# Axial attention over 256 columns: a new order of the odd column, of GpSimd's work and of one transpose

### What does this kernel compute?

```python
x = x + attention(group_norm(x, 32 groups), ...)    # x: (1, 256 s, 256 i, 256 c), float32

def attention(m, msa_mask, ln_w, ln_b, wq, wk, wv, wg, bg, wo, bo):   # 8 heads of 32
    m_norm = (m - mean(m)) * rsqrt(var(m) + 1e-5) * ln_w + ln_b       # over c
    q, k, v = heads(m_norm @ wq.T), heads(m_norm @ wk.T), heads(m_norm @ wv.T)
    gate = sigmoid(heads(m_norm @ wg.T + bg))
    # q, k, v, gate are times the mask; for each column i and head: 256 x 256 logits over s
    logits = where(pair_mask, q @ k.T / sqrt(32), -1e9)
    o = softmax(logits) @ v * gate * mask
    return o @ wo.T + bo
```

### What does the change do?

GpSimd's order within a pair changes: the normalisation of the previous pair's even column moves from the end of the pair to the beginning of the next, with the reciprocal standard deviations (`make_rstd`) between its two parts; the input's scale and shift stand together before the odd column's key additions; the residual addition comes last. `make_z` becomes four operations with two scalars per partition each. On TensorE the odd column starts with the transposes of z, the output projection and the q and k projections move one place ahead, and in the even column the transpose of the maxima comes after the output projection. ScalarE's and VectorE's orders follow. SyncE loads the row sums after the first of four key blocks, and `run_sm` waits for the other three at the second unit.

```diff
@@ sync
                 if left >= 1:
-                    stack_k(pair + 1, 1 - par, (0, 1))
+                    stack_k(pair + 1, 1 - par, (0,))
                 if not first:
                     load_rsum(2 * pair - 1, 1)
                 if left >= 1:
-                    stack_k(pair + 1, 1 - par, (2, 3))
+                    stack_k(pair + 1, 1 - par, (1, 2, 3))
@@ gpsimd
-            def make_z(pair):
+            def make_rstd(pair):
                 pool.wait_ge(s_row_stats, pair + 1)
                 nc.gpsimd.tensor_tensor(row_rstd[:, :], row_mv[:, :, 1], ln_eps[:, :], ALU.add).then_inc(s_row_rstd, 1)
                 pool.wait_ge(s_row_rstd, 2 * pair + 1)
                 nc.gpsimd.tensor_tensor(row_rstd[:, :], row_rstd[:, :], minus_half[:, :], ALU.pow)\
                          .then_inc(s_row_rstd, 1)
+
+            def make_z(pair):
+
+                for r in range(NQ * 2):
+                    last = nc.gpsimd.tensor_scalar(xn[:, r, :], xn[:, r, :], row_mv[:, r, 0:1], row_rstd[:, r:r + 1],
+                                                   ALU.subtract, ALU.mult)
+                last.then_inc(s_z, 1)
+
+            def carry_rstd(pair):
                 pool.wait_ge(s_row_rstd, 2 * pair + 2)
-                rows = [P, NQ * 2, C]
-                nc.gpsimd.tensor_tensor(xn[:, :, :], xn[:, :, :], row_mv[:, :, 0:1].to_broadcast(rows), ALU.subtract)\
-                         .then_inc(s_z, 1)
-                pool.wait_ge(s_z, 2 * pair + 1)
-                nc.gpsimd.tensor_tensor(xn[:, :, :], xn[:, :, :], row_rstd[:, :].unsqueeze(2).to_broadcast(rows), ALU.mult)\
-                         .then_inc(s_z, 1)
+                nc.gpsimd.tensor_tensor(pool_carrier[:, :], minus_half[:, 0:1], minus_half[:, 0:1], ALU.mult)
...
             def body(pair, half, par, first, left):
+                if not first:
+                    normalise(2 * pair - 2, 0)
+                if left >= 2:
+                    make_rstd(pair + 2)
+                    if first:
+                        carry_rstd(pair + 2)
+                    else:
+
+                        pool.wait_ge(s_row_rstd, 2 * (pair + 2) + 2)
+                if not first:
+                    og_lo(2 * pair - 2, 0)
                 if left >= 2:
                     make_z(pair + 2)
                 add_keys(2 * pair, 0)
...
                 if not first:
                     normalise(2 * pair - 1, 1)
                     og_lo(2 * pair - 1, 1)
-                add_bo(pair, half, par)
-
-                add_keys(2 * pair + 1, 0)
+
                 if left >= 3:
                     scale_x(pair + 3)
+                    shift_x(pair + 3)
+                add_keys(2 * pair + 1, 0)
                 add_keys(2 * pair + 1, 1)
-                if left >= 3:
-                    shift_x(pair + 3)
-                normalise(2 * pair, 0)
-                og_lo(2 * pair, 0)
+                add_bo(pair, half, par)
...
@@ scalar, odd column
+                if left >= 2:
+                    drain_hi("zt", 0, pair + 2, par)
                 exps(c, 0)
-                if left >= 2:
-                    drain_hi("zt", 0, pair + 2, par)
-                exps(c, 1)
                 if left >= 2:
                     drain_hi("zt", 1, pair + 2, par)
                 store_rsum(c - 1, 0)
+                exps(c, 1)
+                if left >= 2:
+                    drain_hi("q", 0, pair + 2, par)
                 exps(c, 2)
...
@@ vector, odd column
                 reciprocal(c - 1)
+                if left >= 2:
+                    drain("zt", 0, pair + 2, par)
                 if left >= 1:
                     maxes(c + 1, 0)
                 if left >= 2:
-                    drain("zt", 0, pair + 2, par)
+                    drain("zt", 1, pair + 2, par)
                 if left >= 1:
                     maxes(c + 1, 1)
-                if left >= 2:
-                    drain("zt", 1, pair + 2, par)
                 if not first:
                     drain("out", 1, pair - 1, 1 - par)
                 if left >= 1:
                     maxes(c + 1, 2)
+                if left >= 2:
+                    drain("q", 0, pair + 2, par)
+                if left >= 1:
+                    maxes(c + 1, 3)
                 gate(c - 1, 0, pair, par)
...
@@ tensor
-                    pe.wait_ge(s_z, 2 * at + 2)
+                    pe.wait_ge(s_z, at + 1)
...
-                    for g in ((0,), (1,), (2, 3), ())[unit]:
+                    for g in ((0,), (1, 2, 3), (), ())[unit]:
...
+                if not first:
+                    run_job("out", 0, pair, -1, par)
                 run_shift(c + 1)
-                if not first:
-                    run_job("out", 0, pair, -1, par)
                 run_weighted(c, 0, pair, par)
                 run_sums(c, True)
 
                 c = 2 * pair + 1
                 next_half = half if par == 0 else half + 1
-                run_st(c, 1, par, 0)
-                if left >= 1:
-                    run_sm(c + 1, 0, next_half, 1 - par, 0)
                 if left >= 2:
                     run_job("zt", 0, pair, 2, par)
                     run_job("zt", 1, pair, 2, par)
+                if left >= 1:
+                    run_sm(c + 1, 0, next_half, 1 - par, 0)
+                run_st(c, 1, par, 0)
+                if not first:
+                    run_job("out", 1, pair, -1, par)
                 run_st(c, 1, par, 1)
                 if left >= 1:
                     run_sm(c + 1, 0, next_half, 1 - par, 1)
-                if not first:
-                    run_job("out", 1, pair, -1, par)
-                for unit in (2, 3):
-                    if left >= 1:
-                        run_sm(c + 1, 0, next_half, 1 - par, unit)
-                    run_st(c, 1, par, unit)
-                    if left >= 2:
-                        run_job("q", unit - 2, pair, 2, par)
+                if left >= 2:
+                    run_job("q", 0, pair, 2, par)
+                if left >= 1:
+                    run_sm(c + 1, 0, next_half, 1 - par, 2)
+                run_st(c, 1, par, 2)
+                if left >= 2:
+                    run_job("q", 1, pair, 2, par)
+                if left >= 1:
+                    run_sm(c + 1, 0, next_half, 1 - par, 3)
+                run_st(c, 1, par, 3)
+                if left >= 2:
+                    run_job("k", 0, pair, 2, par)
                 if left >= 1:
                     run_shift(c + 1)
-                if left >= 2:
-                    run_job("k", 0, pair, 2, par)
                 run_weighted(c, 1, pair, par)
```

More of the change, by code:

```diff
@@ L66, in build_msa @@
         minus_half = sb("minus_half", [P, 4])
+        pool_carrier = sb("pool_carrier", [P, 1])
         ln_eps = sb("ln_eps", [P, 4])
@@ L400, in add_keys @@
                          .then_inc(s_key_sums, 1)
[L402 to L405, removed]
+            for pair in range(2):
+                affine(pair)
+                make_rstd(pair)
+                carry_rstd(pair)
+                make_z(pair)
             affine(2)
             def body(pair, half, par, first, left):
+                if not first:
[8 more added lines that the diff above has]
+                    og_lo(2 * pair - 2, 0)
                 if left >= 2:
@@ L415, in body @@
                     og_lo(2 * pair - 1, 1)
-                add_bo(pair, half, par)
-                add_keys(2 * pair + 1, 0)
                 if left >= 3:
                     scale_x(pair + 3)
+                    shift_x(pair + 3)
+                add_keys(2 * pair + 1, 0)
                 add_keys(2 * pair + 1, 1)
-                if left >= 3:
-                    shift_x(pair + 3)
-                normalise(2 * pair, 0)
-                og_lo(2 * pair, 0)
+                add_bo(pair, half, par)
             over_pairs(pool, body)
+            normalise(LAST - 1, 0)
+            og_lo(LAST - 1, 0)
             normalise(LAST, 1)
@@ L500, in body @@
                 c = 2 * pair + 1
-                exps(c, 0)
                 if left >= 2:
                     drain_hi("zt", 0, pair + 2, par)
-                exps(c, 1)
+                exps(c, 0)
                 if left >= 2:
@@ L507, in body @@
                 store_rsum(c - 1, 0)
+                exps(c, 1)
+                if left >= 2:
+                    drain_hi("q", 0, pair + 2, par)
                 exps(c, 2)
                 if left >= 2:
-                    drain_hi("q", 0, pair + 2, par)
+                    drain_hi("q", 1, pair + 2, par)
                 exps(c, 3)
                 if left >= 2:
-                    drain_hi("q", 1, pair + 2, par)
+                    drain_hi("k", 0, pair + 2, par)
                 if left >= 1:
                     send_shift(c + 1, 0, 1 - par)
-                if left >= 2:
-                    drain_hi("k", 0, pair + 2, par)
                 og_hi(c - 1, 0)
@@ L716, in body @@
                     maxes(c + 1, 2)
-                gate(c - 1, 0, pair, par)
```

(7 more changed lines are left out.)

### What does the profiler show before the change?

How to read it: one execution, slowest core, us unless ns; L and a number is a source line. 1 busy time by engine, 2 the same in 40 slices (tenths; PEclk the granted TensorE clock), 3 DMA queues, 4 the chain that set the end, 5 groups by cost and what they waited for, 6 DMA issues and landing times.

```text
span 4230.5 us, 105520 instructions
## 1 busy us (share of the span) xinstructions
PE 3866.6 (91%) x36896; PEld 3226.7 (76%) x36896; DVE 3157.8 (75%) x6351; ACT 1822.5 (43%) x2305; POOL 3409.4 (81%) x1937
## 2 busy tenths in 40 slices
PE   0039999999999999999999999999999999999997
PEld 0037888888888888888888888888888888888886
DVE  7947777777777777777777777777777777777775
ACT  0014444444444444444444444444444444444443
POOL 0038888888888888888888888888888888888886
PEclk6569999999999999999999999999999999999999
DMA  7826666666676666666666666666666666676664
GB/s 301 358 63 174 172 185 169 185 169 185 167 187 171 181 178 178 179 173 186 168 184 170 182 172 181 178 175 181 173 186 168 185 170 186 167 184 173 182 177 123
DMA packets 439286, 764.39 MB, mean 181 GB/s; under 512 B 69452, under 2 KB 108492, under 8 KB 437196
## 3 DMA queue, kind: packets, MB, share of 16 engines
q1 hardware_dynamic: 394200, 742.98, 63.6%
q10 hardware_dynamic: 45056, 21.00, 1.8%
HBM read 272.70 MB, written 84.16 MB: 84 GB/s over the span
## 4 chain that ended last, share of the span: by engine, by line
SPq 24%; PE 19%; issue 18%; POOL 17%; DMA 12%; DVE 8%; ACTq 1%; ACT 1%; POOLq 0%; DVEq 0%
SPq L244 13%; SPq L252 7%; DMA rsum_all<-rsum_rows 6%; PE psum L789 6%; POOL key_sums L399 5%; PE psum L851 4%; PE psum L838 4%; DMA qs<-shift 4%; POOL xn L356 3%; POOL xn L350 3%; POOL og L387 3%; POOL og_lo L391 3%; DMA xs<-in_x_dram 2%; PE psum L810 2%; SPq L257 2%
## 5 line engine op out<-in xcount | busy, mean ns | idle before, releaser
L615 DVE TENSOR_REDUCE neg_max<-psum 128x2 f32<-128x512 f32 x2048 | 1301.8, 678 | 58.6 <-PE psum L838 43.0
L453 ACT ACTIVATE probs<-psum 128x1024 f32<-128x1024 f32 x1024 | 1048.9, 1024 | 660.1 <-PE psum L851 658.9
L399 POOL TENSOR_TENSOR key_sums<-probs 128x1024 f32<-128x1024 f32 x512 | 1221.5, 2397 | 13.1 <-ACT probs L453 11.7
L838 PE MATMUL psum<-ks,qs 97*128 97x256 f32 x4096 | 705.4, 290 | 38.8 <-DVE neg_max L615 14.0
L851 PE MATMUL psum<-qs,ks 99*128 99x256 f32 x4096 | 688.4, 290 | 38.5 <-DMA qs<-shift 30.7
L838 PEld LDWEIGHTS psum<-ks,qs 97*128 97x128 f32 x4096 | 599.2, 190 | 122.1 <-DVE neg_max L615 74.4
L851 PEld LDWEIGHTS psum<-qs,ks 99*128 99x128 f32 x4096 | 558.1, 190 | 89.9 <-DMA qs<-shift 59.3
L469 ACT ACTIVATE og_hi<-og 128x512 fp32r<-128x512 f32 x256 | 161.7, 632 | 1054.0 <-POOL og L387 1054.0
L866 PE MATMUL psum<-probs,v 128*32 128x256 f32 x8192 | 496.7, 383 | 1.2 <-issue 1.2
L379 POOL TENSOR_TENSOR xb<-xb,bo_row 128x1024 f32<-128x1024 f32 x128 | 308.0, 2406 | 221.1 <-DMA xb<-in_x_dram 221.1
L391 POOL TENSOR_TENSOR og_lo<-og,og_hi 128x512 fp32r<-128x512 f32 x256 | 328.3, 1282 | 189.9 <-ACT og_hi L469 189.9
(11 more groups left out here) (127 smaller groups left out, 8175.4 us busy)
## 6 DMA issues: line engine op xcount, KB each, us to landing
qs<-stage_q SPq DMA_DIRECT2D x1536, 128.0 KB, 2.4
ks<-stage_k SPq DMA_DIRECT2D x1536, 128.0 KB, 3.0
xs<-in_x_dram SPq DMA_DIRECT2D x16, 4096.0 KB, 12.2
xt<-in_x_dram SPq DMA_DIRECT2D x128, 512.0 KB, 4.1
xb<-in_x_dram SPq DMA_DIRECT2D x128, 512.0 KB, 3.6
rsum_all<-rsum_rows SPq DMA_DIRECT2D x256, 256.0 KB, 3.0
out_dram<-xb SPq DMA_DIRECT2D x128, 512.0 KB, 2.9
rsum_rows<-rsum ACTq DMA_DIRECT2D x256, 64.0 KB, 2.1
```

Source lines behind the costliest of these rows:

```text
L399: nc.gpsimd.tensor_tensor(key_sums[:, m, :, :], probs[:, m, 0, :, :], probs[:, m, 1, :, :], ALU.add)\
L453: nc.scalar.activation(probs[:, unit // 2, unit % 2, :, :].rearrange("p g q -> p (g q)"), st_psum.rearrange("p b n -> p (b n)"), ACT.Exp). ...
L615: nc.vector.tensor_reduce(neg_max[:, :, unit + 4 * h], sm_psum[:, h, :].rearrange("p (q k) -> p q k", q=NQ), X, ALU.max, negate=True).then ...
L838: last = nc.tensor.matmul(sm_psum[:, h, q * S:(q + 1) * S], qs[par][0:ROWS_MAX, head, col * S + q * P:col * S + (q + 1) * P], ks[par][0:RO ...
```

### What were the times without the change?

| | |
|---|---|
| time, median of 3 runs | 4237.41 us (4236.38 to 4243.47) |
| profiled execution: its own time / its span | 4232.33 us / 4230.5 us |
| mean granted TensorE clock | 0.968 of full speed; 1.00 in the stretch from 2000 to 2620 us |
| TensorE matmuls busy | 3866.6 us, 91% of the span |
| TensorE weight loads busy | 3226.7 us, 76% |
| VectorE busy | 3157.8 us, 75% |
| ScalarE busy | 1822.5 us, 43% |
| GpSimd busy | 3409.4 us, 81% |
| DMA | 764.39 MB, mean 181 GB/s |

### What did the forecast say?

The prediction took TensorE to bound the steady part, two columns taking 30.9 us. Holds of 0.94 and 0.4 us, summed as 1.3 us in each of about 126 pairs, save 165 us: 4075 us, range 4010 to 4190.

### Faster or slower?

Run time went down by 1.4%.

The changed kernel takes 4176.81 us (median of 4 runs, 4176.50 to 4178.82) beside 4236.9 us before (median of 4): a ratio of 0.9857, 95% interval 0.984 to 0.9874. It is faster by 60 us, where 162 were forecast. Its profiled execution has a span of 4174.6 us.

A forecast was written before the change was run, and what follows sets the result against it.

The forecast's parts named there:

- VectorE would no longer stand before the row statistics: VectorE's queue stood 2.64 us until GpSimd's shift of xn ended; the shift would end over 5 us earlier.
- this would give 0.94 us a pair: Even column, second unit: maxima matmuls 0.49 us late, then 1.10 us where the next group takes 0.65; 0.94 us regained.
- the forecast's 0.94 + 0.4 = 1.34 us a pair: Even column's hold plus odd column's small holds; the prediction gave the sum as 1.3 us in each pair.
- the wait that the residual addition would lose at its new place: GpSimd: the residual addition had waited 221.1 us in all for its load; it moves to the pair's end.
- small holds in the odd column would give 0.4 us: TensorE, odd column: transposes first and output projection before the second score unit give back part of small holds, 0.4 us.
- transposing the maxima behind the even column's output projection costs nothing unless their copy to the stacks lands late: Moving the maxima's transposes back costs nothing unless their copy lands after the later first score unit.
- The way to slower, by the four scalar operations: GpSimd normalisation: four operations cost 9.5 us for 3.8, a pair 32.3 us, time about 4420 us; slower had chance 0.12.

### Why the forecast had the direction right and the size wrong

**The main cause of the measured outcome.** GpSimd's new order brought the gain, and the new order of TensorE, with that of the engines that follow it, gave part of it back. With GpSimd's program alone, in the otherwise old kernel, the time was 4154.25 us; with the whole change it was 4176.81 us, against 4236.9 us before; with the other engines' new orders alone it was 4388.12 us. In that last kernel GpSimd waits 3.5 us a pair for the residual's load, ahead of the odd column's key additions, and TensorE's row sums wait for these. What the whole change gave back is above all one new wait: in every pair TensorE's second score group of the even column waits 0.52 us for an exponential, at the very place where VectorE's wait had gone.

**That VectorE would no longer stand before the row statistics: right.** The idle time of 2.64 us before them is gone: GpSimd's shift now ends at 2017.97 us, 6.5 us before the statistics begin. With it went the wait of TensorE's weight loads for VectorE's maxima in the even column, 34.0 us from 1000 to 3000 us before.

**That this would give 0.94 us a pair: the step that failed, twice over.** The forecast took 0.94 us as lost at the even column's second unit, where TensorE waited for VectorE's maximum, and counted all of it as gained. First, the size was read from a single pair. Over some 28 pairs, the even column's stretch around the second unit, from the first v projection to the end of the second, takes 4.51 us before and 3.81 us where nothing holds it, 0.70 us and not 0.94. Second, the step ended at the old wait and did not ask what would hold the same place next. In the changed kernel the stretch takes 4.62 us: the maxima matmuls start at once, and the score group right behind them waits for the exponential, 0.52 us and a slower start, in each of 67 pairs. The net of this term was a loss of 0.11 us. The trace of before held a sign of it. In the forecast's own pair the score group started at 2025.72 us, so that without the 0.94 us it would have been due at 2024.78; the exponential that it needs ran until 2025.34 (GpSimd, on the path to it, had lost 1.92 us to the residual's load):

```profile
2024.33 1.01 ACT L453 ACTIVATE probs<-psum 128x1024 f32<-128x1024 f32 x1
```

**How the forecast's 0.94 + 0.4 = 1.34 us a pair came to 0.52.** The reading from a single pair takes 0.24 us off, the new wait 0.81 (4.62 - 3.81); the new order in the odd column gave 0.08 more than forecast, the odd row sums 0.13 that were not forecast, and the rest 0.02. Over the whole trace the 125 distances from one pair to the next average 30.58 us before and 30.07 us after, 64 us in all where the measured times differ by 60.

**Where the new wait comes from.** It closes a loop: last exponential of the odd column, key addition (2.39 us), residual addition (2.39), normalisation (1.28), rounding on ScalarE (0.63), a projection's drain (0.67), exponential (1.02), second score group of the even column. The forecast reckoned only with the wait that the residual addition would lose at its new place, last in the pair; that it lost (221.1 us of idle time went), but it now stands ahead of the even column's normalisation. The loop is no longer for that: before, the input's shift stood in the same place and took as much.

```profile
2017.21 2.38 POOL L399 TENSOR_TENSOR key_sums<-probs 128x1024 f32<-128x1024 f32 x1
2019.55 2.40 POOL L356 TENSOR_TENSOR xn<-xn,gn_shift_row 128x1024 f32<-128x1024 f32 x1
2021.88 1.31 POOL L387 TENSOR_TENSOR og<-og_raw,rsum_all 128x512 f32<-128x512 f32 x1
```

What became shorter is the time that TensorE's order leaves the loop. In the kernel with GpSimd's order alone (4154.25 us) the loop is the same, and the even column's second score group never waits for the exponential, which has ended 0.6 us before it, against 0.05 us in the changed kernel. There one more q projection of 1.4 us lies behind the odd column's last score group, as its TensorE rows show:

```profile
2012.83 0.64 PE L867 MATMUL psum<-qs,ks 99*128 99x256 f32 x4
2013.31 0.39 PE L805 MATMUL psum<-zt_hi,w_hi_q 128*128 128x512 f32 x1
...
2023.59 0.63 PE L867 MATMUL psum<-qs,ks 99*128 99x256 f32 x4
```

From that group to the even column's second one are 10.76 us. In the changed kernel, whose order has both q projections ahead of the last group, they are 2029.92 - 2019.95 = 9.97 us with the wait of 0.52 us in them:

```profile
2019.95 0.64 PE L866 MATMUL psum<-qs,ks 99*128 99x256 f32 x4
2020.43 0.39 PE L804 MATMUL psum<-zt_hi,w_hi_k 128*128 128x512 f32 x1
```

So TensorE's new order leaves the loop less time than it needs. This is read from the two traces and not shown by a run: the q projection was not moved by itself.

**That this one wait was the whole loss, the first theory after the result: wrong as well.** With ScalarE's rounding put behind the exponential, in the changed kernel, that wait went and the time rose to 4195.15 us, because the output projection then waited for the low part of the normalised column (44.9 us in 66 pairs). With the rows' normalisation in two operations instead, 1.1 us less on GpSimd, the time hardly moved (4173.91 us). With both it was 4150.56 us. Two loops through GpSimd have nearly the length of the pair, and shortening one leaves the other.

**That small holds in the odd column would give 0.4 us: right in kind and near in size.** The new order there gave 0.48 us: 0.34 where the first score group had waited for the shift rows, because transposes and maxima matmuls now come ahead of it, and 0.14 in the column itself. The kernel with the other engines' new orders and GpSimd's old one shows both: 0.99 us for the even row sums up to the next group and 11.06 us for the odd column, where before they took 1.33 and 11.22. That with GpSimd's order alone shows neither (1.36 and 11.38). The 0.13 us at the odd row sums belongs to GpSimd's order, which alone brings them from 1.12 to 0.99 us. The forecast said that transposing the maxima behind the even column's output projection costs nothing unless their copy to the stacks lands late; that holds, as TensorE's matmuls waited 17.5 us for the copy from 1000 to 3000 us before, and 0.2 us after.

**The way to slower, by the four scalar operations: it did not happen.** They took 4.9 us and not the 9.5 us that a setup operation of 32 elements suggested; with GpSimd idle for 1.4 us a pair elsewhere, the 1.1 us over the two operations of before cost at most 3 us by themselves (4173.91 us without them).

**What stays open.** Over the whole trace the mean distance of two pairs is 30.07 us with the whole change and 29.89 us with GpSimd's order alone: 0.18 us, 22.7 us in 125 distances, which is the whole difference of the measured times. From 1000 to 1900 us, TensorE's new order on top of GpSimd's gives 0.67 us a pair at the even row sums and in the odd column, and loses 0.81 in the even column. The 0.81 us are not simply to be had back: with the bias addition cut to one element per partition, which leaves out 2.2 us of GpSimd's work a pair, the even column's wait went and the time was still 4153.11 us. What holds the kernel there, with 35% of the chain that ended last on SyncE's queue, was not tried.

### What carries over to other kernels?

When a wait is to go, follow the held instruction one step further: list what else it, and the instruction right behind it, will need, and when that comes, before counting the wait as gain. Read a wait's size as a mean over many turns of the loop, never from one. Where several loops through an in-order engine have nearly the length of the period, shortening one may show nothing, so test them together; and try each half of a two-part change alone, since one half may be worth more than the whole.

### What did the runs show of the hardware?

In the changed kernel, GpSimd's two-operand operations took 1285 ns for 512 elements a partition (`og_lo`) and 2396 ns for 1024 (`key_sums`), so 2.17 ns for each further element ((2396 - 1285) / 512). The Trainium skill gives about 2.6 cycles per element for such an operation in "GPSIMD Engine Reference", section 3.1, and 1.2 GHz in section 1, which is 2.17 ns; the trace agrees.

The same engine's operation with two scalars per partition took 1228 ns for 256 elements, against 1899 ns for a two-operand operation over 1024 elements whose second operand is broadcast (the kernel before). Subtracting and multiplying in one pass, in four operations instead of two, was thus slower here: 4.9 us for 3.8 us a pair.
